# Two transformer blocks on 8 cores: the order of the first loads, one read for core C's keys, its second group held back, and new turns

## The chip, the cores and the metric

The program runs on all 8 NeuronCores of one Trainium2 chip, the same program on each, with an eighth of the batch. A core has five engines with an instruction queue each: PE (TensorE, matrix products and transposes into PSUM), DVE (VectorE), ACT (ScalarE), POOL (GpSimd) and SP (SyncE, which here issues every DMA). They run side by side and wait for each other only through semaphores. The metric is device microseconds of the slowest core, as the median of several executions.

## The reference

`x` is 32 sequences of 256 tokens with 128 features; each core gets 4 sequences. Cut to what matters:

```python
mod = (silu(c) @ wmod)                      # shifts, scales and gates of both layers
h = layernorm(x) * (1 + ca) + sa
x = x + ga * attn_A(h)                      # causal, 8 heads of 64, positions added to q and k
h = layernorm(x) * (1 + cb) + sb
x = x + gb * blocks_B(h)                    # 2 x (windowed rotary attention + GEGLU), depth 2
# second layer
h = layernorm(x) * (1 + ca) + sa
x = x + ga * attn_C(h)                      # 16 heads of 8, rotary, all keys
h = layernorm(x) * (1 + cb) + sb
x = x + gb * ffn_D(h)                       # inputs and weights rounded to FP4 by blocks of 16
```

`attn_C` is softmax(q k^T / sqrt(8)) v for 16 heads with 256 queries and 256 keys.

## The kernel before

**Lanes.** Each of a core's 4 sequences is a lane: a, b, c, d (numbers 0 to 3). A lane has its own SBUF tensors and two PSUM banks. A fifth list of steps, s, is the set-up: quantization of D's weights (`W.quant`), the rotary tables (`xpos`) and the late loads. `lane_steps` gives the steps of a lane in order: norm, A.qk (four products of q and k), v, the pairs of heads of core A, the two B blocks, C.qk, C.v, C.split, C.stack, core C, and D.

**Turns.** Every engine walks through all steps of all lanes, in an order that is written out for it in `TURNS`: "b3 a2" means three steps of lane b, then two of lane a. `in_turns` reads it. A step in which an engine has nothing to do issues nothing there. An engine does its instructions strictly in that order, so one that waits holds up all that stand behind it in that engine's list, whatever lane they are of.

**First loads.** `setup_loads` yields the loads in the order in which SP issues them (L627): the identity, x of lane a, `c_t`, the first part of `wmod`, x of lanes b and c, the three thirds of `wqkv_a` with the positions `pe_qk` behind the first third and on its semaphore `a_loaded[0]`, the rest of `wmod`, the masks, D's weights (`fp4_loaded`, of which `w_down` is the last), and then all that is needed later. DVE's first `W.quant` step waits for all of D's weights. PE's step `mod` multiplies `c` with a part of `wmod`; `mod1` is the second part.

**Core C.** q and k of a lane are split into three bfloat16 parts each by C.split (q on POOL, k on DVE). To lay them out for the 72-row products of core C they go through DRAM: six writes to `bounce_q` and `bounce_k` (C.stack 0 to 5), then reads into `stacks`, for the heads of group 0 (C.stack 6 for q, 7 for k) and of group 1 (8 and 9). The q read repeats each of 24 rows three times in a row; the k read puts the same 24 rows three times below each other, by three DMAs. A read of one group of one side is 288 KB in pieces of 4 KB. `stack_loaded[g]` counts the DMAs of a group: 2 + 3 for group 0 (with the row of ones, `c_ones`), 1 + 3 for group 1. SP waits for the parts before the reads of group 0.

PE's step "max" n (L783) makes the scores of one head, from which DVE takes the negated maxima (L1223); the first of a group waits for `stack_loaded[g]`. After 8 heads the maxima are turned to rows on PE ("rows", L793), copied by ACT and brought into the stack by a DMA (`neg_rows`, L675); then "weights" (L803) makes the scores again, transposed and with the maxima subtracted, and ACT takes the exponentials. "values" (L820) multiplies with v.

Of the kernel before, what the change touches and what calls it, by code (L numbers as in the profile page):

```python
# [25 lines left out]
P = 128  # L26
# [187 lines left out]
def in_turns(turns, steps):  # L214

    at = [0] * len(steps)
    for n, runs in enumerate(turns.split()):
# [19 lines left out]
    ),  # L237
    "gpsimd": (
# [13 lines left out]
    ),  # L252
    "tensor": (
# [14 lines left out]
    ),  # L268
    "scalar": (
# [14 lines left out]
    ),  # L284
    "vector": (
# [24 lines left out]
def build(nc, ctx, a, out, n_batch):  # L310
# [99 lines left out]

    ident_loaded = sem("ident_loaded")
    mod_loaded = [sem(f"mod_loaded{part}") for part in range(2)]
    a_loaded = [sem(f"a_loaded{n}") for n in range(3)]
    masks_loaded = sem("masks_loaded")
    xpos_loaded = [sem(f"xpos_loaded{l}") for l in range(DEPTH)]
    b_loaded = [sem(f"b_loaded{l}") for l in range(DEPTH)]
# [1198 lines left out]
```

## Time and profile before

| | |
|---|---|
| median of 3 executions | 434.7 us (432.38 to 434.73) |
| the profiled execution | 434.55 us |
| its span on the slowest core, core 5 | 432.8 us |
| spans of the 8 cores | 427.8 to 432.8 us |
| mean granted clock of PE on core 5 | 0.952 |
| busy: PE, DVE, ACT, POOL | 375.2, 336.0, 291.8, 162.9 us |

The span runs from the first to the last instruction of a core; the execution's time has 1.75 us more around it. All stretches below are in microseconds from the span's start, of core 5.

### The profile page before, as it was taken

To read this page: it belongs to the slowest core of one execution; us is meant where nothing else is said; L and a number is where in the kernel's file an instruction comes from. 1 tells how busy PE (TensorE), PEld (TensorE's weight loads), DVE (VectorE), ACT (ScalarE), POOL (GpSimd) and SP (SyncE) were. 2 spreads that over 40 slices of the span, in tenths; PEclk is the share of its full clock that TensorE was granted. 3 is DMA by queue.
4 is the path that set the end of the run, shared out by engine and by line. 5 is a ranking of instruction groups with operands and counts; after the bars stand their busy time and mean duration, and the time that the engine had idled before them with its cause. 6 is when DMAs were issued, how large, how long until landed. Compare 5 with 4: busy or idle time off the path is not lost.

```text
span 432.8 us, 7879 instructions; the slowest of 8 cores (427.8 to 432.8 us)
## 1 busy us (share of the span) xinstructions
PE 375.2 (87%) x2433; PEld 245.9 (57%) x2433; DVE 336.0 (78%) x1135; ACT 291.8 (67%) x787; POOL 162.9 (38%) x220
## 2 busy tenths in 40 slices
PE   2988999999989899899988979888769899987656
PEld 2655667556656666567655757675545445554334
DVE  4698544797898558887799767799798879796993
ACT  1127989777998998879787898653333558874132
POOL 5002455568579615765168534642033000000000
PEclk9998999999999999999999999999877969999588
DMA  6970000000000000000000002223223500000001
GB/s 162 304 235 0 2 2 2 2 2 0 2 2 1 2 1 2 2 1 2 0 2 0 3 5 84 79 70 95 59 69 99 127 4 3 2 2 2 1 12 36
DMA packets 15452, 15.99 MB, mean 37 GB/s; under 512 B 2110, under 2 KB 13096, under 8 KB 15400
## 3 DMA queue, kind: packets, MB, share of 16 engines
q1 hardware_dynamic: 15412, 15.50, 13.0%
q8 instruction: 20, 0.33, 0.3%
q14 instruction: 20, 0.16, 0.1%
HBM read 13.30 MB, written 2.10 MB: 36 GB/s over the span
## 4 chain that ended last, share of the span: by engine, by line
PE 49%; ACT 19%; DVE 17%; DMA 6%; issue 5%; SPq 3%; POOL 1%; POOLq 0%; DVEq 0%
ACT back L1106 9%; PE banks L894 8%; PE banks L888 7%; PE banks L839 6%; PE banks L871 5%; PE banks L901 4%; PE banks L989 3%; ACT front L1118 3%; PE banks L820 3%; PE banks L803 3%; PE banks L783 2%; DMA front<-bounce_k 2%; SPq L627 2%; ACT L1082 2%; PE banks L857 2%
## 5 line engine op out<-in xcount | busy, mean ns | idle before, releaser
L763 POOL TENSOR_TENSOR back<-back,rz 128x256 f32<-128x256 f32 x96 | 70.4, 755 | 80.6 <-DVE rz L1272 80.6
L1118 ACT ACTIVATE front<-banks 128x512 f32<-128x512 f32 (+3 forms) x116 | 71.0, 642 | 31.5 <-PE banks L894 18.7
L1118 ACT ACTIVATE back<-banks 128x512 f32<-128x512 f32 (+1 forms) x120 | 57.1, 496 | 35.5 <-PE banks L803 17.4
L1257 DVE CUSTOM_DVE_ANT_0 back<-banks,masks 128x128 f32<-128x128 f32 x192 | 52.6, 330 | 29.1 <-PE banks L839 28.9
L1106 ACT ACTIVATE back<-back,bias,qk_rn 128x128 f32<-128x128 f32 (+1 forms) x128 | 64.9, 512 | 1.3 <-DVE bias L1266 1.2
L717 POOL TENSOR_TENSOR rstd<-rstd,minus_half 128x2 f32<-128x2 f32 x24 | 16.7, 697 | 126.0 <-DVE rstd L1330 125.7
L894 PE MATMUL banks<-wqkv_b,shifted 128*128 128x512 f32 x96 | 50.0, 616 | 2.3 <-DVEq L1397 1.9
L1223 DVE TENSOR_REDUCE neg_c<-banks 128x2 f32<-128x512 f32 x64 | 41.2, 683 | 7.9 <-PE banks L783 7.6
L723 POOL TENSOR_TENSOR back<-back 128x512 f32<-128x512 f32 x32 | 40.5, 1273 | 11.7 <-DVE back L1393 11.3
L839 PE MATMUL banks<-front 64*128 64x128 f32 (+2 forms) x384 | 40.8, 333 | 3.9 <-DVE negmax L1257 2.0
L871 PE MATMUL banks<-front 128*64 128x128 f32 (+2 forms) x384 | 37.6, 320 | 2.2 <-ACT front L1118 1.9
L871 PEld LDWEIGHTS banks<-front 128*64 128x64 f32 x384 | 23.3, 136 | 21.8 <-ACT front L1118 12.6
L839 PEld LDWEIGHTS banks<-front 64*128 64x128 f32 x384 | 26.0, 188 | 15.3 <-issue 12.8
L783 PE MATMUL banks<-front 72*128 72x256 bf16 x128 | 25.5, 301 | 8.0 <-DVE neg_c L1223 4.2
L857 PE MATMUL banks<-ident,back 128*128 128x128 f32 x96 | 27.1, 282 | 3.9 <-issue 1.7
L901 PE MATMUL banks<-hT,early 128*128 128x256 f32 x96 | 27.0, 429 | 3.3 <-DVE front L1350 2.6
L1106 ACT ACTIVATE back<-back,negmax 128x128 f32<-128x128 f32 x64 | 28.2, 447 | 1.3 <-DVE negmax L1257 1.2
L803 PE MATMUL banks<-front 75*128 75x256 bf16 x128 | 24.7, 283 | 2.5 <-ACT back L1118 1.7
L901 PE MATMUL banks<-hT,w 128*128 128x256 f32 (+1 forms) x96 | 25.2, 403 | 2.0 <-ACT front L1182 1.2
L858 PE MATMUL banks<-ident,back 128*128 128x128 f32 x96 | 26.2, 273 | 0.0
L859 PE MATMUL banks<-ident,back 128*128 128x128 f32 x96 | 26.2, 273 | 0.0
L1388 DVE TENSOR_TENSOR back<-banks,xpos 128x512 f32<-128x512 f32 x32 | 21.8, 682 | 3.5 <-ACT front L1159 3.3
(153 smaller groups left out, 772.9 us busy)
## 6 DMA issues: line engine op xcount, KB each, us to landing
front<-bounce_q SPq DMA_DIRECT2D x8, 288.0 KB
front<-bounce_k SPq DMA_DIRECT2D x24, 96.0 KB
wqkv_b<-in_wqkv_b SPq DMA_DIRECT2D x2, 768.0 KB
early<-in_wqkv_a SPq DMA_DIRECT2D x3, 256.0 KB, 6.8
bounce_q<-back SPq DMA_DIRECT2D x12, 64.0 KB, 1.6
bounce_k<-back SPq DMA_DIRECT2D x12, 64.0 KB
w<-in_w SPq DMA_DIRECT2D x2, 341.0 KB
normed<-in_x SPq DMA_DIRECT2D x4, 128.0 KB, 3.8
```

Source lines behind the costliest of these rows:

```text
L723: g.tensor_tensor(qk_cos[L][:, u, :], qk_cos[L][:, u, :], qk_sin[L][:, u % 2, :], ALU.add).then_inc(rotary_sum[L], 1)
L763: last = g.tensor_tensor(weights, weights, rz[L][:, two, t:t + 1].broadcast_to([P, 2, cols.stop - cols.start]), ALU.mult)
L803: last = mm(ps(L, name)[:, s * T:(s + 1) * T], k[0:CSTACK, h, s * P:(s + 1) * P], q[0:CSTACK, h, :], start=True, stop=True)
L839: last = mm(ps(L, f"S{p}.{a}")[:, cols_of(core, t)], qT[L][rows, c, t * P:(t + 1) * P], kT[L][rows, c, first_key(core, t):(t + 1) * P], st ...
L857: tp(turned[:, 0:P], weights[:, 0:P], ident[:])
L871: last = mm(acc[DH * a:DH * (a + 1), s * P:(reach, T)[s]], v_ab[L][:, s, 2 * c + a, :], probsT[L][:, a, s * reach:(reach, reach + P)[s]], ...
L894: mm(ps(L, name)[:, 0:w.shape[-1]], src[:, t * P:(t + 1) * P], w, start=True, stop=True).then_inc(sem_filled(L, name), 1)
L901: last = mm(ps(L, name)[0:w.shape[-1], col:col + T], w, src, start=True, stop=True)
L1106: last = f(weights, weights, ACT.Exp, scale=scale, bias=shift[:, b, t:t + 1], accum_out=z[L][:, b, t:t + 1])
L1118: f(dst, src, func).then_inc(sem_taken(L, name), 1)
L1223: v.tensor_reduce(neg_c[L][:, C_ORDER[n], :], ps(L, name).rearrange("p (t n) -> p t n", t=NT), AX_X, ALU.max, negate=True).then_inc(sem_ta ...
L1257: last = v.tensor_tensor_reduce(pair_probs[L][:, b, mine], ps(L, name)[:, cols_of(core, t)], masks[:, 0 if core == "A" else 1, mine], -1.0 ...
```

## The change

1. In `setup_loads` the first third of `wqkv_a` is loaded ahead of x of lanes b and c; the positions come behind these, on a semaphore of their own (`positions_loaded`), for which DVE waits in every A.qk step.
2. Core C's reads move to a helper, `stack_transfer`. The keys of a group are read by one DMA of 288 KB instead of three of 96 KB: its source counts the three copies outermost and the 24 rows inside them.
3. The reads of group 1 wait on SP until everything of group 0 has landed (`stack_loaded[0]`).
4. `TURNS` is written anew for all five engines.

```diff
-        for L in range(1, LANES - 1):
-            yield x_loaded[L], x_in[L][:], a["x"][L].rearrange("(t p) e -> p t e", p=P)
         for n in range(3):
             part = slice(n * INNER, (n + 1) * INNER)
             yield a_loaded[n], wqkv_a[:, part], a["wqkv_a"][:, part]
             if n == 0:
-                yield a_loaded[0], pe_qk[:], a["c_pe_qk"].rearrange("n p t -> p n t")
+                for L in range(1, LANES - 1):
+                    yield x_loaded[L], x_in[L][:], a["x"][L].rearrange("(t p) e -> p t e", p=P)
+                yield positions_loaded, pe_qk[:], a["c_pe_qk"].rearrange("n p t -> p n t")
...
-    STACK_DMAS = [2 + CROWS, 1 + CROWS]
+    STACK_DMAS = [3, 2]
...
+    def stack_transfer(eng, mine, split_step, L, n):
+        if n < len(C_PARTS):
+            done, w, m = C_PARTS[n]
+            if w != mine:
+                return
+            eng.wait_ge(split_step, done)
+            rows = bounce_q[L][m] if w == 0 else bounce_k[L][:, m]
+            eng.dma_start(rows, parts[L][:, w, m, :]).then_inc(parts_bounced[w][L], 16)
+            return
+        g, w = divmod(n - len(C_PARTS), 2)
+        if w != mine:
+            return
+        cols = slice(CGROUP * T * g, CGROUP * T * (g + 1))
+        if g == 0:
+            eng.wait_ge(parts_bounced[w][L], 16 * CROWS)
+        else:
+            eng.wait_ge(stack_loaded[0][L], 16 * STACK_DMAS[0])
+        if w == 0:
+            rows = bounce_q[L].rearrange("m d h n -> (m d) (h n)")[:, cols].unsqueeze(1).broadcast_to(
+                [CROWS * CDH, CROWS, CGROUP * T])
+        else:
+            rows = bounce_k[L].rearrange("d m h n -> (d m) (h n)")[:, cols].unsqueeze(0).broadcast_to(
+                [CROWS, CROWS * CDH, CGROUP * T])
+        eng.dma_start(stacks[L][0:C_DATA, w, CGROUP * g:CGROUP * (g + 1), :], rows).then_inc(stack_loaded[g][L], 16)
...
             elif phase == "C.stack":
+                n, = args
                 sp.wait_ge(k_split_step[L], 1)
...
-                rows = bounce_k[L].rearrange("d m h n -> (d m) (h n)")[:, cols]
-                for part in range(CROWS):
-                    sp.dma_start(stacks[L][CROWS * CDH * part:CROWS * CDH * (part + 1), w, heads, :],
-                                 rows).then_inc(stack_loaded[g][L], 16)
+                stack_transfer(sp, 0, q_split_step[L], L, n)
+                stack_transfer(sp, 1, k_split_step[L], L, n)
...
+                dve.wait_ge(*all_loaded(positions_loaded))
                 dve.wait_ge(*is_filled(L, name))
```

The turns are too long to show. Of the steps that issue something, these stand in another order where it matters below (W00 is `W.quant` 0 0, W08 its last step for the first weights, W10 and W11 the first two for `w_down`; "c.qk2" is lane c's third A.qk):

```
DVE, from the tenth step
  old  c.qk0 c.qk1 c.qk2 W00 a.qk0 W01 W02 W03 W04 a.qk1 W05 W06 c.qk3 W07 b.qk0 W08 a.qk2 W10 a.qk3 W11 ... xpos b.qk1 c.scores0
  new  c.qk0 c.qk1 W00 W01 c.qk2 W02 W03 W04 c.qk3 W05 a.qk0 W06 a.qk1 b.qk0 W07 a.qk2 W08 W10 W11 a.qk3 ... xpos c.scores0 b.qk1
PE, first steps
  old  c.x a.x b.x a.mod0 c.feat a.feat c.qk0 ...     then v: c.v0 a.v0 a.v1 c.v1 a.mod1 c.scores0
  new  a.x a.mod0 c.x a.feat b.x c.feat b.feat c.qk0 ...  then v: c.v0 a.v0 a.v1 c.v1 a.mod1 c.scores0
PE, core C
  old  d.turn2 c.max0 b.out     c.max8 ... a.max0 c.rows0     a.rows0 ... b.max0 ... a.weights0    d.max0 b.rows0
  new  b.out c.max0 d.turn2     c.max8 ... c.rows0 a.max0     b.max0 ... a.rows0 ... a.weights0    b.rows0 d.max0
SP, core C (stack 6, 7: group 0; 8, 9: group 1)
  old  b.stack0-9 c.rows1 d.stack0 a.rows0 d.stack1-9 b.rows0 ...
  new  b.stack0-8 c.rows1 b.stack9 a.rows0 d.stack0-7 b.rows0 d.stack8-9 ...
```

## Rows read from the trace of the kernel before

**Rows 1.** The page, 40 equal slices: PE's busy tenths, its granted clock.

```profile
PE   2988999999989899899988979888769899987656
...
PEclk9998999999999999999999999999877969999588
```

**Rows 2.** The chain that ended last, merged pieces: start, length, what.

```profile
10.68 6.96 DMA front<-in_w_down
...
299.26 5.64 DMA front<-bounce_k
...
336.46 2.19 DMA bounce_k<-back
...
339.54 4.11 DMA front<-bounce_k
```

**Rows 3.** Timeline of PE in core C: start, length, instruction, idle before and releaser.

```profile
304.94 0.39 PE L783 MATMUL banks<-front 72*128 72x256 bf16 x2 [1.88 <-DMA front<-bounce_k]
...
335.01 0.38 PE L803 MATMUL banks<-front 75*128 75x256 bf16 x2
...
343.69 0.39 PE L783 MATMUL banks<-front 72*128 72x256 bf16 x2 [1.74 <-DMA front<-bounce_k]
```

**Rows 4.** A stretch of the first loads: busy times, PEclk, DMA share, GB/s.

```profile
4.00:8.50 4.50, 1.35 (x7) 1.38 (x8) 2.03 (x11) 0.21 (x1) 1.99 (x11) 1.00 0.82 191
```

**Rows 5.** Timeline of DVE, 13 to 35 us.

```profile
16.33 0.69 DVE L1353 TENSOR_TENSOR front<-banks,pe_qk 128x512 f32<-128x512 f32 x1 [0.18 <-PE banks L901]
17.66 0.95 DVE L533 TENSOR_REDUCE front<-front 128x48 f32<-128x768 f32 x1 [0.64 <-DMA front<-in_w_down]
...
27.32 0.68 DVE L1353 TENSOR_TENSOR front<-banks,pe_qk 128x512 f32<-128x512 f32 x1
27.91 0.17 DVE L535 TENSOR_SCALAR front<-front 128x22 f32<-128x22 f32 x1
...
33.98 0.29 DVE L1257 CUSTOM_DVE_ANT_0 back<-banks,masks 128x128 f32<-128x128 f32 x1 [0.64 <-PE banks L839]
```

**Rows 6.** DMA issues on SP in core C: start, time of issuing, line, copy, how many.

```profile
296.84 0.85 SPq L658 DMA_DIRECT2D front<-bounce_q  x1
298.43 1.24 SPq L663 DMA_DIRECT2D front<-bounce_k  x3
...
324.59 1.79 SPq L663 DMA_DIRECT2D front<-bounce_k  x3
330.96 0.78 SPq L675 DMA_DIRECT2D front<-neg_rows  x1
...
338.71 1.24 SPq L663 DMA_DIRECT2D front<-bounce_k  x3
```

**Rows 7.** Stretches with one kind of copy: c_ones, q's write, keys' write, q's read, neg_rows.

```profile
312.90:312.95 0.05, 0.05 (x2) 0.05 (x1) 0.05 (x1) 0.04 (x2) 0.00 (x0) 1.00 2.13 492
293.40:293.50 0.10, 0.10 (x3) 0.07 (x2) 0.10 (x1) 0.10 (x1) 0.10 (x1) 1.00 0.94 282
296.50:296.80 0.30, 0.13 (x2) 0.12 (x3) 0.30 (x3) 0.20 (x2) 0.00 (x0) 1.00 0.53 154
...
298.50:298.60 0.10, 0.00 (x0) 0.00 (x0) 0.10 (x1) 0.00 (x0) 0.00 (x0) 1.00 1.54 328
...
298.80:299.60 0.80, 0.22 (x2) 0.22 (x3) 0.80 (x3) 0.00 (x0) 0.00 (x0) 1.00 0.72 287
307.30:307.50 0.20, 0.20 (x2) 0.16 (x1) 0.00 (x0) 0.00 (x0) 0.20 (x1) 0.50 0.23 54
```

**Rows 8.** Longer stretches of core C, columns as in rows 4.

```profile
303.00:305.00 2.00, 0.12 (x2) 0.06 (x2) 0.80 (x2) 0.86 (x3) 0.00 (x0) 1.00 0.74 186
...
335.00:342.00 7.00, 6.67 (x58) 3.58 (x55) 6.69 (x15) 5.57 (x10) 0.00 (x0) 1.00 0.41 112
...
346.00:353.00 7.00, 6.58 (x46) 2.72 (x46) 4.39 (x11) 2.50 (x5) 0.00 (x0) 0.53 0.03 6
```

More of the change, by code:

```diff
@@ L413, in build @@
     a_loaded = [sem(f"a_loaded{n}") for n in range(3)]
+    positions_loaded = sem("positions_loaded")
     masks_loaded = sem("masks_loaded")
@@ L640, in phase_step @@
             elif phase == "C.stack":
+                n, = args
                 sp.wait_ge(k_split_step[L], 1)
-                n, = args
-                if n < len(C_PARTS):
-                    done, w, m = C_PARTS[n]
-                    sp.wait_ge((q_split_step, k_split_step)[w][L], done)
-                    rows = bounce_q[L][m] if w == 0 else bounce_k[L][:, m]
-                    sp.dma_start(rows, parts[L][:, w, m, :]).then_inc(parts_bounced[w][L], 16)
-                    return
-                g, w = divmod(n - len(C_PARTS), 2)
-                heads, cols = slice(CGROUP * g, CGROUP * (g + 1)), slice(CGROUP * T * g, CGROUP * T * (g + 1))
-                if g == 0:
-                    sp.wait_ge(parts_bounced[w][L], 16 * CROWS)
-                if w == 0:
-                    rows = bounce_q[L].rearrange("m d h n -> (m d) (h n)")[:, cols]
-                    sp.dma_start(stacks[L][0:C_DATA, w, heads, :], rows.unsqueeze(1).broadcast_to(
-                        [CROWS * CDH, CROWS, CGROUP * T])).then_inc(stack_loaded[g][L], 16)
-                    return
-                rows = bounce_k[L].rearrange("d m h n -> (d m) (h n)")[:, cols]
-                for part in range(CROWS):
-                    sp.dma_start(stacks[L][CROWS * CDH * part:CROWS * CDH * (part + 1), w, heads, :],
-                                 rows).then_inc(stack_loaded[g][L], 16)
+                stack_transfer(sp, 0, q_split_step[L], L, n)
+                stack_transfer(sp, 1, k_split_step[L], L, n)
             elif phase == "x_out":
```

123 rows, old and new, of the table TURNS are left out of this document.

## Prediction

> **What bounds the kernel now.** I read the page first: its slices show PE full from 11 us to the last tenth, with two places where the granted clock falls, about 300 to 355 us and after 390 us [rows 1]. The middle, 45 to 300 us, is four lanes interleaved on a full PE, and the change leaves it nearly alone: compared step by step, the old and the new orders of each engine differ by less than one place on average, and every step that issues something stands within a few places of its old one (a few setup steps seem to move further, but only on engines where they issue nothing). So two stretches decide: the first 35 us and the opening of core C.
>
> The chain of waits then says what ends last in each [rows 2]. At the start it is the load of `w_down`, issued at 10.68 and landed 6.96 us later; DVE waits for it and starts the weights' quantization at 17.66. In core C it is the reads of the keys back from DRAM: the last read of lane a's group 0 is 5.64 us from issue to landing, that of lane d 4.11 us, and lane d's is fed by the 2.19 us write of the keys. The sequence of PE shows the holes: before lane a's first score at 304.94 PE idles 1.88 us for `bounce_k`, before lane d's at 343.69 it idles 1.74 us [rows 3]. Behind the second hole PE is full until 390, so what moves 343.69 moves the end.
>
> **First loads and their turns.** The change puts the 256 KB of `wqkv_a`'s first third ahead of the x of lanes b and c, 128 KB each; the bytes and the issues ahead of `w_down` stay the same, so I keep its landing. At the 191 GB/s of 4.0 to 8.5 us [rows 4], lane c's x comes 262 KB / 191 = 1.4 us later. Lane c is still the first to reach A.qk. Its second A.qk was done by 16.33 [rows 5] and would be done by 17.7 at the latest, level with the 17.66 at which `w_down` lets DVE go on; so this delay is hidden, and its cover is that wait. Without that cover it costs 1.4 us. Lane a's earlier transposes and earlier `mod0` gain nothing for the same reason.
>
> What isn't hidden is one turn: DVE took lane c's third A.qk (0.69 us) at 16.33, ahead of the quantization. Now it stands behind the first two steps of it. Lane a's fourth A.qk, which frees the bank for lane a's second v, ran at 27.32; ahead of it there is now 0.69 us of lane c and one more small quantization step (0.17). Behind that v queue, in PE's order, the second v of lane c, `mod1` and lane c's first scores; DVE waits for those scores (0.64 us idle at 33.98), and then the exponentials. So +0.86 us. Bounds: 0, if ACT's idle time ahead of its first exponential takes it up; below nothing is excluded, as DVE cannot start before 17.66 and has 0.69 us more to do after it. I take +0.86, because DVE has no gap between 17.66 and 33.3. The semaphore of the positions adds a wait that is over: `pe_qk` has the same bytes ahead of it as before.
>
> **Keys in one read.** Per group of eight heads, three 96 KB reads (24 rows each, 1.24 us of issue for three) become one of 288 KB whose source counts 3 copies outermost, then 24 rows. Issue costs what q's single read costs, 0.85 us [rows 6]: 0.4 us saved, on a queue that idles then. The price is in how wide the transfer runs. I read that from the DMA share of stretches in which one kind of copy moves alone [rows 7]: q's write (128 rows outermost) 0.94; the keys' write (8 outermost) 0.53, that is 8 of 16; q's read (24 outermost) 0.72, about 12 of 16; the three-row `neg_rows` 0.23, about 3 or 4 of 16. Width follows the outermost count, and the new read has 3. At q's 287 GB/s on 12, three move 72 GB/s: 288 KB takes 4.1 us (5.5 us at the 54 GB/s of `neg_rows`). Against it stands the three-row `c_ones`, whose records show 492 GB/s; but 24 KB bunched in 0.05 us says little of duration, so I go by `neg_rows`, and by q's rate because its pieces are the same 4 KB.
>
> The Trainium skill (DMA: Bandwidth & Descriptors, section "Why a DMA increments its semaphore by 16 and not by 1") has a rule for this: the largest count up to 16 that divides the outermost sizes of both sides. That is 16, 8 and 12 for the first three copies above, with which the trace's 0.94, 0.53 and 0.72 agree, and 3 for the new read; by it the sum comes out as below.
>
> Lane a's q read was issued at 296.84 and its first packets stand at 298.50, 1.7 us later [rows 6, 7]; so a new read lands 1.7 + 4.1 = 5.8 us after its issue (7.2 at the upper bound). Lane a: issued at 298.43 [rows 6], landed 304.2 instead of 304.9: its wait shrinks 0.7, of which I count 0.2, since c's max 8 and rows 0 now run before it in the same hole. Lane c: lane b's output product, eight matmuls, now stands ahead of c's first score on PE and covers it: nothing. Lane d is the price.
>
> **Second group held back.** Its reads now wait on SP until group 0 has landed. Behind that wait are, for lane b: lane c's rows 1, then lane b's own keys, then lane a's rows 0, then lane d's six writes. Lane b's group 0 was issued ahead of 324.59, so it is in by 324.59 + 5.8 = 330.4 and the wait itself is over; but the keys' read of group 1, issued at 324.59 in an idle queue, now goes out after the 0.78 us issue of 330.96, at 331.75 [rows 6], and on its three engines it runs until 331.75 + 5.8 = 337.6. Lane d's writes are behind it there; 36 KB of them fall on each of those three, 1.9 us at the 19 GB/s of one engine (154 on 8). So lane d's keys are written by 339.4 and its read goes out at 339.5 instead of 338.71. It lands at 345.3, not 343.65: +1.6 us.
>
> Lane a's rows 0 leaves at 332.6, behind the same read. Lane a's first weights product needs it and ran at 335.01 without a wait [rows 3]. It would now stand still until about 337.9; PE, which came to lane d's first score at 343.69 - 1.74 = 341.95, then comes to it at 344.85, still before 345.3. So this costs nothing on top, and it costs 2.9 us as soon as the read of lane d is no longer later. The held-back groups themselves are needed late (lane d's 30 steps of PE behind its first score): nothing.
>
> **Sum.** 0.86 - 0.2 + 1.6 = +2.3 us on the profiled execution's 434.55 (span 432.8 and 1.75 around it): 436.9; that execution agrees with the median of 434.7 to 0.15. With the 5.5 us transfer it is 438.6, with nothing lost at the start 436.0.
>
> **Rivals.**
>
> First, faster: the read is as fast as q's. A gather of 72 rows that is spread over 12 engines moves in 294.9 KB / 287 = 1.0 us, 1.5 with its ragged end, and lands 3.2 us after issue; nothing of group 1 competes any more (at 303 to 305 us the two groups shared 186 GB/s [rows 8]). Lane a lands at 301.6, before PE wants it at 304.94 - 1.88 = 303.06: -1.88. Lane d at 339.3 + 3.2 = 342.5: -1.15. With +0.86 that is -2.2: 432.4. For it speak `c_ones`; against it the widths. It decides if the width is above 6. The Trainium skill (same page, section "Bandwidth") advises few large transfers over many small ones, which points this way; no run here shows it for a transfer of this kind.
>
> Second, slower by the clock: the hole at 335 drops PE to 1.2 GHz. The holes at 303 to 305 and 342 to 344 were each followed by such a stretch, mean 0.53 from 346 to 353 [rows 8]. Then the 6.7 us of PE work left before lane d's score go at half speed for up to 7 us, and PE reaches it near 347.5 instead of 345.3: +2.2, 439.1.
>
> Third, nothing: the reads stay hidden, or DVE, 6.69 of 7.00 us busy at 335 to 342 [rows 8], is what sets lane d anyway, and the start's loss is absorbed: 434.7.
>
> **How the numbers follow.** Forecast 0.47, faster rival 0.28, clock rival 0.16, nothing 0.09. The likeliest gives 436.9, its own range 435.5 to 438.8. One in ten below: the faster rival's lower part, 431.9; one in ten above: the clock rival with the upper transfer, 440.2. What a measurement of this kernel can tell from no change is about 1%, 4.3 us. Faster by that needs 430.4: a sixth of the first rival and some unforeseen order, 0.10. Slower needs 439.1: half of the clock rival, the forecast's tail, and unforeseen orders, 0.21. Same 0.69.
>
> **What would show it.** Right: a keys' read of some 6 us from issue to landing at a DMA share near 0.2; lane d's first score near 346; PE idle before lane a's first weights product, waiting for `neg_rows`; lane c's first scores on DVE near 34.8; `w_down` still at 17.6. Wrong: a share of 0.7 in the keys' reads and holes before lanes a and d under 1 us (first rival); the clock at 0.5 from 338 on (second). A `w_down` that lands earlier would overturn the start, and a PE that fills the hole at 335 with other lanes' work the rest.

## The result and the profile after

The changed kernel takes 442.96 us (median of five executions, 442.7 at the least; a sixth took 441.81) against 434.7: ratio 1.0206, 95% interval 1.0174 to 1.0238. The forecast was 436.9 in a range of 431.9 to 440.2, so the change is slower by 8.3 us by the medians, 8.9 by the ratio, where 2.2 were forecast. In some executions, in all of `one_wide_read`, `rows_on_act` and `turns_rows_on_act` and in all of the kernel before on the chip of the last pair, pairs of cores ran at a mean clock of 0.78 to 0.92; these cores are left out of the median spans given here and below, and such executions out of the ratios and of the times that the experiments compare. The median span of the other cores is 437.7 us after (46 cores); the kernel before has 429.8 to 431.3 on the three chips of the experiments.

The profiled execution took 443.21 us, with its longest span, 441.4, on core 0 (of before it was core 5; core 0 of before has lane a's first score at 304.95 and lane d's at 343.66, within 0.03 of [rows 3]). The page's slices, as in [rows 1]:

```profile
PE   2889999999999899999898888696676999988656
...
PEclk9998999999999999999999999989958569999588
```

From slice 26 on (276 us) PE has holes, down to 6 tenths, and the clock falls to 5 tenths in slices 30 and 32, where the kernel before had 7 and 9. The chain of waits (start, length, what) names what ends last, as in [rows 2]:

```profile
3.63 6.16 DMA normed<-in_x
...
278.05 7.72 DMA front<-bounce_k
...
299.62 7.92 DMA front<-bounce_k
...
308.92 5.12 DMA front<-neg_rows
...
334.92 7.07 DMA front<-neg_rows
```

`w_down` has left the chain. At the start it is now lane c's x; in core C it is two keys' reads of 7.7 and 7.9 us (5.64 and 4.11 before), and behind them the rows of maxima, 12 KB that take 5 to 7 us to land. SP's issues, core 0 (start, time of issuing, line, copy), beside [rows 6]:

```profile
278.05 0.74 SPq L644 DMA_DIRECT2D front<-bounce_k  x1
285.83 0.77 SPq L644 DMA_DIRECT2D front<-bounce_q  x1
...
299.62 0.74 SPq L644 DMA_DIRECT2D front<-bounce_k  x1
307.61 0.78 SPq L644 DMA_DIRECT2D front<-bounce_q  x1
308.44 0.43 SPq L667 DMA_DIRECT2D front<-in_c_ones  x1
308.92 0.81 SPq L684 DMA_DIRECT2D front<-neg_rows  x1
...
334.17 0.70 SPq L644 DMA_DIRECT2D front<-bounce_k  x1
334.92 0.74 SPq L684 DMA_DIRECT2D front<-neg_rows  x1
...
343.92 0.73 SPq L644 DMA_DIRECT2D front<-bounce_k  x1
```

The hold-back makes this view a stopwatch: q's read of group 1 goes out when group 0 has landed, so the pairs 278.05 to 285.83 and 299.62 to 307.61 are the keys' read from issue to landing, 7.8 and 8.0 us. On core 5, on which the prediction was worked out, it is 6.9:

```profile
298.25 0.74 SPq L644 DMA_DIRECT2D front<-bounce_k  x1
305.19 0.79 SPq L644 DMA_DIRECT2D front<-bounce_q  x1
```

Between 307 and 309 the view of core 0 also shows lane c's rows of maxima standing behind lane a's hold-back. PE in core C, beside [rows 3] (start, length, instruction, idle before and releaser). The lines are the first scores of lanes c and a, the first weights product of lane c, its first one of group 1 (weights 8), the first weights product of lane a and the first scores of lane d:

```profile
285.82 0.39 PE L792 MATMUL banks<-front 72*128 72x256 bf16 x2 [2.04 <-DMA front<-bounce_k]
...
307.59 0.61 PE L792 MATMUL banks<-front 72*128 72x256 bf16 x4 [2.02 <-DMA front<-bounce_k]
...
314.08 0.39 PE L812 MATMUL banks<-front 75*128 75x256 bf16 x2 [1.83 <-DMA front<-neg_rows]
...
337.48 0.39 PE L812 MATMUL banks<-front 75*128 75x256 bf16 x2 [2.10 <-DMA front<-neg_rows]
...
342.03 0.61 PE L812 MATMUL banks<-front 75*128 75x256 bf16 x2 [0.98 <-DMA front<-neg_rows]
...
353.12 1.03 PE L792 MATMUL banks<-front 72*128 72x256 bf16 x4
```

And DVE at the start, core 0, beside [rows 5]: lane c's second A.qk, the first step of the quantization, lane c's third A.qk, lane a's fourth, lane c's first scores:

```profile
17.83 0.69 DVE L1360 SCALAR_TENSOR_TENSOR front<-banks,pe_qk 128x512 f32<-128x512 f32 x1 [0.50 <-PE banks L910]
18.44 0.94 DVE L531 TENSOR_REDUCE front<-front 128x48 f32<-128x768 f32 x1
...
19.52 0.68 DVE L1363 TENSOR_TENSOR front<-banks,pe_qk 128x512 f32<-128x512 f32 x1
...
28.89 0.68 DVE L1363 TENSOR_TENSOR front<-banks,pe_qk 128x512 f32<-128x512 f32 x1
...
35.20 0.29 DVE L1266 CUSTOM_DVE_ANT_0 back<-banks,masks 128x128 f32<-128x128 f32 x1 [1.10 <-PE banks L848]
```

In core C the first scores of lanes c and a come 2.5 and 2.6 us later than on core 0 before, lane a's first weights product 7.0 (342.03 for 335.07), lane d's first scores 9.5 (353.12 for 343.66), and 8.7 of it are left at the end (441.4 for 432.7). On core 5 the two first scores come 1.6 and 0.2 us later (285.23 and 305.17 for 283.60 and 304.94) and lane a's first weights product 4.2, behind one long wait:

```profile
339.25 0.61 PE L812 MATMUL banks<-front 75*128 75x256 bf16 x2 [4.17 <-DMA front<-neg_rows]
```

Its lane d is 6.2 us late (349.89 for 343.69), of which 2.6 are left at the end (435.4 for 432.8). Three stretches of core 0 with the columns of [rows 4]: the keys' read alone (for [rows 7]), and two that stand in [rows 8]:

```profile
281.00:285.80 4.80, 2.17 (x10) 1.61 (x10) 3.58 (x13) 3.05 (x9) 2.92 (x5) 1.00 0.16 59
...
335.00:342.00 7.00, 3.96 (x28) 1.54 (x25) 3.65 (x6) 1.79 (x3) 0.51 (x1) 0.71 0.40 123
346.00:353.00 7.00, 6.74 (x38) 3.03 (x36) 4.36 (x11) 2.77 (x5) 0.00 (x0) 0.50 0.15 56
```

A share of 0.16 is 2.6 of 16 engines, and 59 GB/s. From 335 to 342 PE is 3.96 us busy in place of 6.67; after the holes its granted clock is 0.50, which is 1.2 GHz.

### The profile page after: what moved, and what is told of

Read it like the earlier page. It is cut to its first block, busy times and chain, and to the rows that moved or that the text cites. A ratio compares the mean times of both kernels' runs of the same rounds, so it can differ in the third digit from the quotient of the medians.

```text
span 441.4 us, 7887 instructions; the slowest of 8 cores (434.9 to 441.4 us)
## 1 busy us (share of the span) xinstructions
PE 380.1 (86%) x2433; PEld 248.5 (56%) x2433; DVE 335.3 (76%) x1135; ACT 291.7 (66%) x787; POOL 163.4 (37%) x220
## 4 chain that ended last, share of the span: by engine, by line
PE 50%; DVE 19%; ACT 14%; DMA 9%; issue 3%; POOL 3%; SPq 2%; DVEq 0%; ACTq 0%
PE banks L903 8%; PE banks L897 7%; ACT back L1115 5%; PE banks L880 5%; PE banks L848 4%; PE banks L910 4%; PE banks L829 4%; PE banks L812 4%; PE banks L998 4%; PE banks L792 4%; DMA front<-bounce_k 4%; ACT front L1127 3%; DMA front<-neg_rows 3%; DVE back L1266 3%; DVE back L1398 2%
## 5 line engine op out<-in xcount | busy, mean ns | idle before, releaser
L1232 DVE TENSOR_REDUCE neg_c<-banks 128x2 f32<-128x512 f32 x64 | 42.4, 687 | 17.1 <-PE banks L792 16.4
L792 PE MATMUL banks<-front 72*128 72x256 bf16 x128 | 29.7, 341 | 7.6 <-DMA front<-bounce_k 4.1
L812 PE MATMUL banks<-front 75*128 75x256 bf16 x128 | 27.9, 313 | 7.1 <-DMA front<-neg_rows 4.9
L910 PE MATMUL banks<-hT,early 128*128 128x256 f32 x96 | 25.7, 415 | 1.5 <-DVE front L1360 1.1
L897 PE MATMUL banks<-ident,normed 128*128 128x128 f32 x64 | 15.0, 331 | 13.6 <-DMA normed<-in_x 7.7
L910 PE MATMUL banks<-hT,w 128*128 128x256 f32 (+1 forms) x96 | 23.8, 385 | 2.4 <-ACT front L1191 1.9
```

Source lines behind the costliest of these rows:

```text
L792: last = mm(ps(L, name)[:, t * T:(t + 1) * T], q[0:C_DATA, h, t * P:(t + 1) * P], k[0:C_DATA, h, :], start=True, stop=True)
L812: last = mm(ps(L, name)[:, s * T:(s + 1) * T], k[0:CSTACK, h, s * P:(s + 1) * P], q[0:CSTACK, h, :], start=True, stop=True)
L897: last = tp(ps(L, name)[0:rows, col:col + P], src, ident[:])
L910: last = mm(ps(L, name)[0:w.shape[-1], col:col + T], w, src, start=True, stop=True)
L1232: v.tensor_reduce(neg_c[L][:, C_ORDER[n], :], ps(L, name).rearrange("p (t n) -> p t n", t=NT), AX_X, ALU.max, negate=True).then_inc(sem_ta ...
```

## The experiments

**Which of the three parts.** Four kernels on one chip; `three_reads` and `loads_and_turns` put back, in `stack_transfer`,

```diff
-            rows = bounce_k[L].rearrange("d m h n -> (d m) (h n)")[:, cols].unsqueeze(0).broadcast_to(
-                [CROWS, CROWS * CDH, CGROUP * T])
+            rows = bounce_k[L].rearrange("d m h n -> (d m) (h n)")[:, cols]
+            for part in range(CROWS):
+                eng.dma_start(stacks[L][CROWS * CDH * part:CROWS * CDH * (part + 1), w, CGROUP * g:CGROUP * (g + 1), :],
+                              rows).then_inc(stack_loaded[g][L], 16)
+            return
```

and `no_hold` and `loads_and_turns` take out

```diff
-        else:
-            eng.wait_ge(stack_loaded[0][L], 16 * STACK_DMAS[0])
```

`before_one_read` is the kernel before with the first of these the other way round.

> The changed kernel with the keys of a group in three 96 KB reads again; first loads, turns and the hold-back of group 1 stay as changed. Theory W (the single read is slow because it runs on three DMA engines, and that delays group 0 of each lane): the keys land some 3 us after issue, the holes before the first scores of lanes c, a and d shrink to under 1 us, and the time falls to 433 to 436 us. Theory H (the hold-back makes SP stand, and the rows of maxima queue behind it): the wait is shorter but stays, 438 to 440 us. Theory T (the new order of the steps is what costs): 441 to 444 us, no change from the changed kernel's 443.

> The changed kernel without the hold-back: the reads of group 1 go out as soon as SP comes to them; the keys stay one read. Theory W: the two groups' key reads now share the same three engines, group 0 is no faster or lands later, 442 to 447 us. Theory H: lane c's first rows of maxima leave near 306 instead of 308.9, and the time falls to 437 to 439 us. Theory T: 441 to 444 us.

> Only the new order of the first loads, the semaphore of the positions and the new turns; keys in three reads, no hold-back. Theory W: 433 to 436 us, like the run with three reads and the hold-back. Theory H: 433 to 436 us, but clearly below that run (by 3 us). Theory T: 441 to 444 us.

> The kernel before with the keys of a group in one read and nothing else changed: old loads, old turns, no hold-back. Theory W: the reads of both groups queue on three engines, lane a's and lane d's first scores come 4 to 8 us later, 439 to 444 us. Theory H: without the hold-back the read costs little, 435 to 437 us. Theory T: no change, 434 to 435 us.

| kernel | ratio to before, 95% | median span, us |
|---|---|---|
| the change | 1.0206 (1.0174 to 1.0238) | 437.7 |
| `three_reads` | 0.9959 (0.9939 to 0.9979) | 429.2 |
| `no_hold` | 1.0249 (1.0191 to 1.0307) | 438.9 |
| `loads_and_turns` | 0.9957 (0.9938 to 0.9977) | 429.1 |
| `before_one_read` | 1.0258 (1.0225 to 1.0291) | 440.9 |

Theory W holds: 432.5 us with three reads, 445.3 for the kernel before with the single one, which is above the 439 to 444 that it expected. The single read costs 10 us in the new kernel and 11 in the old. Theories T and H fail: with three reads the hold-back changes nothing (432.5 and 432.6), and with the single read its removal gives no gain.

**Is it the one read, or its order?** `one_wide_read` has one read with 24 outermost, `three_narrow_reads` three with 3 outermost:

```diff
# one_wide_read
-            rows = bounce_k[L].rearrange("d m h n -> (d m) (h n)")[:, cols].unsqueeze(0).broadcast_to(
-                [CROWS, CROWS * CDH, CGROUP * T])
+            rows = bounce_k[L].rearrange("d m h n -> (d m) (h n)")[:, cols].unsqueeze(1).broadcast_to(
+                [CROWS * CDH, CROWS, CGROUP * T])
# three_narrow_reads, against three_reads
-            rows = bounce_k[L].rearrange("d m h n -> (d m) (h n)")[:, cols]
+            rows = bounce_k[L].rearrange("d m h n -> m d (h n)")[:, :, cols]
```

> The changed kernel with the keys still in one 288 KB read of the same 72 pieces, but with the 24 rows outermost and the three copies inside, as q's read has them. This puts the keys' rows beside other rows of q, so the scores are other numbers than the reference's; bytes, pieces, waits and instructions are those of the changed kernel. Theory W (the outermost count of 3 is the cause): a DMA share near 0.7 in the keys' read, landing some 3 to 4 us after issue, 431 to 434 us, like three reads. Theory S (one large read is what is slow, whatever its order; the pieces wait for one another): 440 to 444 us.

> The changed kernel with the keys in three 96 KB reads, each of which counts the 3 parts outermost and 8 rows inside them (again other rows of the keys meet those of q, and the scores are other numbers). Theory W: each read runs on three engines, and these are the same three, so the group lands as late as with the single read: 440 to 445 us. Theory S: three reads are fast whatever their order: 431 to 434 us.

The spans of `one_wide_read`:

```profile
core 2: 427.4 us, clock 0.955
core 3: 427.4 us, clock 0.959
...
core 6: 429.8 us, clock 0.948
core 7: 429.3 us, clock 0.955
```

Over five executions the median is 427.8 (28 cores), against 429.8 for the kernel before on that chip. `three_narrow_reads` has 437.2 (16 cores), and a time of 443.63 us. So it is the order of the read's counts, and not how many reads there are: one read may be as fast as three, and three may be as slow as one. SP's stopwatch, lane c's read of the keys and the release of q's next read, for `three_reads` (core 2), `one_wide_read` (core 2) and `three_narrow_reads` (core 0):

```profile
277.87 1.96 SPq L644 DMA_DIRECT2D front<-bounce_k  x3
282.69 0.81 SPq L647 DMA_DIRECT2D front<-bounce_q  x1
```

```profile
276.34 0.78 SPq L644 DMA_DIRECT2D front<-bounce_k  x1
280.73 0.75 SPq L644 DMA_DIRECT2D front<-bounce_q  x1
```

```profile
277.52 2.20 SPq L644 DMA_DIRECT2D front<-bounce_k  x3
286.36 0.79 SPq L647 DMA_DIRECT2D front<-bounce_q  x1
```

4.8, 4.4 and 8.8 us. The DMA share while these reads run says why; the same kernels and cores, columns as in [rows 7]:

```profile
279.50:281.50 2.00, 0.58 (x9) 0.32 (x6) 1.88 (x5) 1.44 (x2) 0.00 (x0) 1.00 0.54 164
```

```profile
278.40:279.40 1.00, 0.07 (x2) 0.00 (x0) 0.93 (x3) 0.86 (x2) 0.00 (x0) 1.00 0.62 193
```

```profile
280.00:285.00 5.00, 2.17 (x10) 1.61 (x10) 3.88 (x13) 3.48 (x10) 2.66 (x4) 1.00 0.16 50
```

Three reads of 3 do not add up to nine engines: their share is the 0.16 of one. The trace does not name the engines, so it stays open whether the three run on the same ones or one behind the other.

**Through which of its uses?** The rows of maxima on the path suggested that group 1's reads stand in their way. `rows_before_keys` puts lane a's rows 0 ahead of lane b's `stack9` in SP's turns; `rows_on_act` lets ACT issue the rows:

```diff
# rows_before_keys, SP's steps
-  b.stack8 c.rows1 b.stack9 a.rows0 d.stack0
+  b.stack8 c.rows1 a.rows0 b.stack9 d.stack0
# rows_on_act
-                sp.dma_start(stacks[L][C_DATA:CSTACK, 0, CGROUP * n:CGROUP * (n + 1), :], neg_rows[L][:, n, :])
+                act.dma_start(stacks[L][C_DATA:CSTACK, 0, CGROUP * n:CGROUP * (n + 1), :], neg_rows[L][:, n, :])
```

> The changed kernel with one step moved in SP's turns: lane a's first rows of maxima go out ahead of lane b's held-back read of group 1's keys, not behind it. If that read is what makes the rows land 7 us after issue, lane a's first weights product comes 3 to 4 us earlier (near 338 us in place of 342) and the time falls by as much, to 438 to 440 us. If lane a's keys or DVE set that product anyway: 441 to 444 us.

> The changed kernel with the DMAs of the rows of maxima issued by ACT, right behind its copy, in place of SP; everything else as changed. If the rows come late because they stand on SP behind the hold-back and behind the key reads in its queue, they now land some 2 to 3 us after their issue, PE's waits for neg_rows (4.9 us on core 0) go, and the time falls to 436 to 440 us. If they come late because the key read fills the same DMA engines whatever queue they are in, or if the late keys alone set the loss: 441 to 444 us.

`rows_before_keys` stands at 1.0227 to before (1.0179 to 1.0274): no gain on the change. Of PE's waits for the rows (4.9 us on core 0 of the changed kernel) 1.1 us are left on core 0 and 0.5 on core 7, and another wait has their place; PE of its slowest core, 7:

```profile
346.37 0.24 PE L796 MATMUL banks<-ident_bf,neg_parts 128*48 128x128 bf16 x1
353.48 1.04 PE L786 MATMUL banks<-front 72*128 72x256 bf16 x4 [6.87 <-DMA front<-bounce_k]
```

Lane d's first scores run at 353.5, here behind their own keys; on core 0 of the changed kernel they run at 353.1, there behind the rows. `rows_on_act` made it worse, a median span of 443.2. On core 3 lane c's rows 1 left ACT at 332.19, 0.75 us behind lane b's read of group 1 on SP, and the chain has

```profile
332.19 9.11 DMA front<-neg_rows
```

On cores 3, 1 and 2 these rows landed 9.9, 9.9 and 8.5 us after the issue of that read, though ACT issued them 0.75, 1.3 and 2.3 us behind it; in the changed kernel lane a's rows 0, from SP, landed 7.8 us after it. So another engine's queue did not get them past the read. The Trainium skill (DMA: Bandwidth & Descriptors, section "Issuing engines are not separate DMA queues") says that DMAs of all engines end on the same 16 DMA engines; these landings agree. The edit also changed an order: in the changed kernel lane c's rows 1 went out ahead of that read (333.30 and 334.17 on core 0), and now SP, which no longer waits for them, issues the read first. How much of the loss is due to this was not tested.

The last pair splits the single read by group, by choosing one read or three per `g` in `stack_transfer`.

> The changed kernel with the single read kept for group 0 alone; group 1's keys in three reads. If the loss comes from the late landing of each lane's own first group (some 7 us from issue, twice the old): lanes c and a still start 2 to 3 us late, lane d's read goes out on time but lands 4 us late, 437 to 440 us. If it comes from group 1's reads of lane b standing ahead of the rows and of lane d's writes: 433 to 435 us.

> The changed kernel with the single read kept for group 1 alone; group 0's keys in three reads. If the late first groups are the loss: 432 to 434 us, as with three reads. If group 1's reads standing ahead of the rows and of lane d's writes are: 438 to 441 us, with PE idle before lane a's first weights product or before lane d's first scores.

Both uses cost, and neither theory alone is right. `first_group_narrow` took 440.7 to 444.9 us, median span 436.9 against 431.3 of before on that chip, +5.6; `second_group_narrow` 437.1 to 439.6, span 433.8, +2.5. Three reads for both stand at -0.9 to before, so the first group's narrow read is worth 6.5 us and the second's 3.4; together they are worth 8.5 (437.7 against 429.2). By the times of the program, the slowest core's, they are worth 9.0 and 6.4 (medians of 441.5 and 438.9 against the 432.5 of three reads), and 10.2 together (442.7). All of this compares across chips. The two overlap either way. PE of the first kernel, core 0, and of the second, core 2:

```profile
285.75 0.39 PE L797 MATMUL banks<-front 72*128 72x256 bf16 x2 [1.59 <-DMA front<-bounce_k]
...
307.26 0.61 PE L797 MATMUL banks<-front 72*128 72x256 bf16 x4 [2.72 <-DMA front<-bounce_k]
...
350.13 1.03 PE L797 MATMUL banks<-front 72*128 72x256 bf16 x4 [2.57 <-DMA front<-bounce_k]
```

```profile
339.35 0.61 PE L817 MATMUL banks<-front 75*128 75x256 bf16 x2 [5.06 <-DMA front<-neg_rows]
```

Each kernel shows one mechanism by itself: in the first the lanes' own first groups are late, in the second the rows of maxima.

**Loads and turns.** `loads_only` has the first hunk of the diff and the wait in A.qk on the kernel before, `turns_only` the new `TURNS` alone; `turns_rows_on_act` adds ACT's issue to the latter.

> The kernel before with the new order of the first loads and the semaphore of the positions alone; old turns, keys in three reads. By the prediction's step for the loads the delay of lane c's x is hidden behind the wait for the last of D's weights: 434 to 435.5 us, no difference. Rival: PE's old order begins with lane c's x, which now comes 2 us later, and nothing takes that up: 436 to 437 us.

> The same kernel as the one with the loads alone, for a time with an interval: no difference (433.5 to 435.5 us) by the prediction's step; 436 to 437 us if lane c's later x costs its 2 us in the old turns, as the single run so far has it.

> The kernel before with the new turns alone; old first loads, keys in three reads, no hold-back. If the 2 us that loads and turns together give come from the turns: 432 to 433 us, with the lead on the kernel before built up between 35 and 285 us. If the turns need the new loads (their PE order begins with lane a's x and mod0, which wait for a part that is loaded early in either order): 434 to 436 us. By the prediction's step on DVE (0.86 us lost at lane c's third A.qk): 435 to 436 us.

> The best so far (new turns alone, keys in three reads, 432.2 us) with the rows of maxima issued by ACT: 430 to 432 us if SP's queue still delays the rows; 432 to 434 us if the 0.8 us of issue on ACT costs as much as it gives.

`turns_only` has ratio 0.9957 (0.9932 to 0.9982), three times of 432.1 to 432.6, median span 428.2 against 429.8. It is some 2 us faster than before, level with `loads_and_turns` and `three_reads`. `loads_only` gave 436.71 and 434.67, one time from either run, median spans 430.8 (36 cores) and 432.1 (32) against 429.8: about 1 to 2 us slower, without an interval. `turns_rows_on_act` has a median span of 430.9, worse than the 428.2 of the turns alone. That the new loads cost time in the old turns is likely, and not shown; the new turns do without the new loads.

## Why the prediction was wrong, point by point

**The width of the keys' read: right.** Three engines, share near 0.2, was forecast and 0.16 measured. The rule of the Trainium skill that was weighed there (DMA: Bandwidth & Descriptors, section "Why a DMA increments its semaphore by 16 and not by 1": 12 for 24 outermost, 3 for 3) is borne out by the 0.16 of the change and of `three_narrow_reads`; the 0.62 of `one_wide_read` is ten engines' worth, nearer to 12 than to 3. The first rival, by which the merged read is as fast as q's, describes `one_wide_read` and not the change.

**Its time from issue to landing: mis-sized, and this is the first step that failed.** Forecast 1.7 + 4.1 = 5.8 us, 7.2 at the upper bound; measured 6.9 on core 5 and 7.4 to 8.0 on core 0. The rate was 59 GB/s, nearer to the bound of 54 from `neg_rows` than to the 72 taken: 294.9 KB / 59 = 5.0 us. With 1.7 that makes 6.7, nearly the whole of core 5's 6.9. What the further 1 us on core 0 is, no run shows; q's read of the same group stands 1.5 us ahead on both cores. The upper bound was also added up wrongly. The transfer stands twice on the prediction's path to lane d, in lane b's read ahead of lane d's writes and in lane d's own: 331.75 + 7.2 + 1.9 + 7.2 = 348.05, which is 4.4 us later and not 1.6, and gives 439.6 us where the sum has 438.6.

**Lanes c and a: "nothing" and -0.2, measured +2.5 and +2.6 on core 0, +1.6 and +0.2 on core 5.** This is the second step. For lane c the landing was not worked out against its cover: the eight matmuls hide less than 2 us, and on core 0 the read landed at 285.77, 2.5 us behind the old first score. Since these matmuls now run first, PE itself loses 1.5 of the 2.5 us (its second score of lane c runs at 286.70 for 285.24), and right behind this hole its clock is 0.50 for 3 us on core 0, on core 5 it is not. For lane a the forecast landing of 304.2 rested on an issue at 298.43. On core 5 it went out at 298.25 and landed at 305.2, where 304.9 was before; on core 0 it went out at 299.62, behind a DVE that in the chain comes from lane c's late scores, and landed at 307.5. `first_group_narrow` has these two holes and lane d's: 6.5 us where the sum had the -0.2 of lane a and a part of lane d's 1.6.

**Lane d and lane a's rows: the right waits, and the other one on the path.** This is the third step. The forecast had lane a's rows 0 behind lane b's read until 337.9 and called that free, because lane d's read, landed at 345.3, would end later; it priced the wait at 2.9 us for the case that it does not. The rows landed at 339.2 on core 5 and 342.0 on core 0, and PE came to lane d's scores at 349.9 and 353.1 without any wait for their keys. So in the profiled execution the wait for the rows, with the clock behind it, ended last. The two waits are side by side all the same: `rows_before_keys` took away most of the one, and with the other in its place the time was the same. Both hang on the same read, and both had grown.

**The second rival happened.** It had PE's clock low from 338 on, at a price of 2.2 us and a chance of 0.16. On core 0 the clock is 0.50 from 338 to 361, for 23 us, where before it was 0.50 from 347 to 353; on core 5 it is 0.50 from 339.5 to 350. PE was busy nearly all of that time, at half speed. The cores of the changed kernel also differ by their clocks: spans of 441.4 and 441.3 at 0.933 and 0.941, of 435.4 at 0.960, and the time is that of the slowest. How much of the loss is clock and how much waiting no experiment separated. An estimate comes from PE's busy time in the two profiled executions, at 2433 matmuls on every core: its median over the eight cores goes from 373.7 to 377.5 us, while that of the spans goes from 431.2 to 437.7. So some 3.8 of 6.5 us are PE running slower, and the rest is PE idle. That core 5 ends 2.6 us later, close to the forecast's 2.3, is chance: its lane d is 6.2 us late and not 1.6, and in the other executions its span was 432.3 to 441.2.

**The start: the turn right, the cover wrong, and then regained.** Forecast +0.86 at lane c's first scores; measured 35.48 for 33.98 on core 5, +1.50. The new turn alone is priced well: `turns_only`, with the old loads, has 34.85 there, +0.87. The rest comes with lane c's x, which the prediction called hidden. It came 2.8 us later on core 0 (first transposes 9.93 for 7.14), not 1.4, so the cover named for it, the wait for `w_down`, was too short: DVE came to the quantization at 18.44 on core 0, with `w_down` landed at 17.1, and at 19.09 on core 5, for 17.66. By core C it was all gone: the transpose ahead of lane c's first score ran at 281.82 on core 5, 282.51 before. That is the new turns of the middle, which the prediction had set at nothing because steps moved by less than a place on average. In `turns_only` lane c's first scores at the start are 0.55 to 0.9 us late on cores 0, 2 and 5, and the same transpose runs 1.2 to 1.3 us early (on core 5 at 281.20); at the end the turns alone give 0.4%, 1.9 us.

**The hold-back, and the semaphore.** Priced at nothing for itself: with three reads it is nothing. With the narrow read it put lane c's rows 0 behind lane a's landing (issued 308.92, copied by ACT from 306.1), which the prediction had looked for in lane b only. No wait for the positions shows in DVE's waits.

## What to carry to other kernels

Before DMAs are merged, look at the outermost count of the new pattern. Here the DMA share followed it (0.62 for 24 outermost, 0.16 for 3), and merging 3 x 24 rows with the 3 outside cost 10 us, where two DMAs fewer saved 0.4 us of issue on a queue that idles. The narrow transfer was paid for twice, by who waits for it and by the small transfers that were issued after it, from SP's queue and from ACT's. A wait that is found to be covered has to be worked out for each lane with the same duration, the longer bound included, since a lane that slips also moves the issue of the next.

## What the runs showed of the hardware

Three DMAs with 3 outermost, issued one behind another, ran at the share of one (0.16). A DMA of 12 KB issued by ACT 0.75 us behind a 288 KB read of SP with 3 outermost took 9.11 us to land. In one execution PE's clock stayed at 0.50 for 23 us on core 0 behind a wait of 2.1 us, and for 10 us on core 5 behind one of 4.2 us. And steps that move by less than one place on average in a 430 us program can be worth 0.4%.
